# Graph layer on one core: second operands of VectorE's products, ranks and scan in PSUM, and TensorE's row tiles nine tiles later

## The edit

- `reset2`, `vals2` and `rank2` are views of two PSUM banks that the earlier stage has left. From group 10 on `values` reads its second operand (the packed indices and weights) from `vals2`, filled by one copy for each group; `hot` reads the ranks from `rank2`, where `quad` now writes them (a copy brings them to `rankf`); the scan of `ranks` reads the resets from `reset2` and is cut into four.
- TensorE's portions of row tiles are taken 9 tiles later (`LAG`) and VectorE's selection matrices 5 tiles later (`SLAG`), in four portions instead of three. On TensorE `above(g + 1)` comes after `total(g)`, on ScalarE `front(g + 1)` after `runs_out(g - 1)` and the first portion.

```diff
-        ewf = carve(EC)
-        packf = carve(EC)
+        packew = carve(2 * EC)
+        packf, ewf = packew[:, 0:EC], packew[:, EC:2 * EC]
...
+        reset2 = bank[3][:, 0:25 * HS]
+        vals2 = bank[4][:, 0:2 * GC].rearrange("p (v j) -> p v j", j=GC)
+        rank2 = bank[4][:, 2 * GC:3 * GC]
...
-        def share(g):
-            lo, hi = early[g]
-            cuts = [lo, lo + (hi - lo) // 4, lo + (hi - lo) * 5 // 8, hi]
-            return [range(cuts[i], cuts[i + 1]) for i in range(3)]
+        LAG, SLAG = 9, 5
+
+        def share(g, late):
+            lo, hi = (max(0, n - late) for n in early[g])
+            cuts = [lo + (hi - lo) * i // 4 for i in range(5)]
+            return [range(cuts[i], cuts[i + 1]) for i in range(4)]
...
             def values(g, h):
...
+                    w = vals2[:, i, h * HC:(h + 1) * HC] if g > G1 + 1 else t[:, g * GC + h * HC:g * GC + (h + 1) * HC]
                     m = v.tensor_tensor(hot_v[h][:, :, i, :],
                                         flags4[k][:, :, h, 1:HS].rearrange("p b j -> p j b"),
-                                        t[:, g * GC + h * HC:g * GC + (h + 1) * HC].unsqueeze(2).broadcast_to([P, HC, NB]),
-                                        ALU.mult)
+                                        w.unsqueeze(2).broadcast_to([P, HC, NB]), ALU.mult)
...
             def ranks(g):
...
-                step(v.tensor_tensor_scan(run, reset, flags[k], 0.0, ALU.mult, ALU.add))
+                if g <= G1 + 1:
+                    step(v.tensor_tensor_scan(run, reset, flags[k], 0.0, ALU.mult, ALU.add))
+                else:
+                    for lo in range(0, 2 * NB, 25):
+                        n = min(25, 2 * NB - lo) * HS
+                        m = v.tensor_tensor_scan(run[:, lo * HS:lo * HS + n], reset2[:, 0:n], flags[k][:, lo * HS:lo * HS + n],
+                                                 0.0, ALU.mult, ALU.add)
+                    step(m)
...
             def quad(g):
+                at = rank2 if g > G1 + 1 else rankf[:, g * GC:(g + 1) * GC]
                 dve.wait_ge(s_quad, g + 1)
...
+                if g > G1 + 1:
+                    v.tensor_copy(rankf[:, g * GC:(g + 1) * GC], rank2)
 
             def hot(g, h):
...
+                r = rank2[:, h * HC:(h + 1) * HC] if g > G1 + 1 else rankf[:, g * GC + h * HC:g * GC + (h + 1) * HC]
+                v.tensor_tensor(hot_s[h], r.unsqueeze(2).broadcast_to([P, HC, RUN]),
                                 iota1[:, 0:RUN].unsqueeze(1).broadcast_to([P, HC, RUN]), ALU.is_equal).then_inc(s_hs, 1)
...
             for g in range(2, NG):                      # VectorE
-                tiles = share(g) if g >= G1 else [()] * 3
+                tiles = share(g, SLAG) if g >= G1 else [()] * 4
...
                 select1(tiles[0])
+                if g > G1 + 1:
+                    step(v.tensor_copy(vals2, packew.rearrange("p (v n) -> p v n", v=2)[:, :, g * GC:(g + 1) * GC]))
                 values(g, 0)
                 steps(g - 1, 4, 5)
+                select1(tiles[1])
                 values(g, 1)
-                select1(tiles[1])
                 steps(g, 0, 1)
                 quad(g)
                 hot(g, 0)
+                select1(tiles[2])
                 steps(g, 1, 2)
                 hot(g, 1)
...
-                select1(tiles[2])
+                select1(tiles[3])
             place(NG - 1)
-            select1(range(EARLY, EARLY + 6))
+            select1(range(EARLY - SLAG, EARLY + 6))
...
             for g in range(G1 + 1, NG):                 # ScalarE
-                if g + 1 < NG:
-                    front(g + 1)
                 runs_out(g - 1)
-                for ns in share(g):
+                for i, ns in enumerate(share(g, LAG)):
                     evac(ns)
+                    if i == 0 and g + 1 < NG:
+                        front(g + 1)
...
             for g in range(G1, NG):                     # TensorE
-                tiles = share(g)
-                if g + 1 < NG:
-                    above(g + 1)
+                tiles = share(g, LAG)
                 segment1(tiles[0])
                 quads(g)
                 total(g)
+                if g + 1 < NG:
+                    above(g + 1)
                 segment1(tiles[1])
                 put(g, 0)
+                segment1(tiles[2])
                 put(g, 1)
-                segment1(tiles[2])
-            segment1(range(EARLY, EARLY + 6))
+                segment1(tiles[3])
+            segment1(range(EARLY - LAG, EARLY + 6))
```

More of the change, by code:

```diff
@@ L787, in quad @@
             def quad(g):
+                at = rank2 if g > G1 + 1 else rankf[:, g * GC:(g + 1) * GC]
                 dve.wait_ge(s_quad, g + 1)
-                step(v.tensor_reduce(rankf[:, g * GC:(g + 1) * GC],
-                                     bank[1 + 4 * (g % 2)][:, F:F + P].rearrange("p (q j) -> p j q", j=GC), AX.X, ALU.add))
+                step(v.tensor_reduce(at, bank[1 + 4 * (g % 2)][:, F:F + P].rearrange("p (q j) -> p j q", j=GC), AX.X, ALU.add))
+                if g > G1 + 1:
+                    v.tensor_copy(rankf[:, g * GC:(g + 1) * GC], rank2)
             def hot(g, h):
@@ L794, in hot @@
                     dve.wait_ge(s_put, g * 2 + h - 1)
-                v.tensor_tensor(hot_s[h],
-                                rankf[:, g * GC + h * HC:g * GC + (h + 1) * HC].unsqueeze(2).broadcast_to([P, HC, RUN]),
+                r = rank2[:, h * HC:(h + 1) * HC] if g > G1 + 1 else rankf[:, g * GC + h * HC:g * GC + (h + 1) * HC]
+                v.tensor_tensor(hot_s[h], r.unsqueeze(2).broadcast_to([P, HC, RUN]),
                                 iota1[:, 0:RUN].unsqueeze(1).broadcast_to([P, HC, RUN]), ALU.is_equal).then_inc(s_hs, 1)
@@ L929, in _ @@
                     decode1(0, CH * T1, 0)
+                    step(v.tensor_copy(reset2, reset[:, 0:25 * HS]))
                 ranks(g)
@@ L1339, in _ @@
             for g in range(G1 + 1, NG):
-                if g + 1 < NG:
-                    front(g + 1)
                 runs_out(g - 1)
-                for ns in share(g):
+                for i, ns in enumerate(share(g, LAG)):
                     evac(ns)
+                    if i == 0 and g + 1 < NG:
+                        front(g + 1)
             runs_out(NG - 1)
-            evac(range(EARLY, NT1))
+            evac(range(EARLY - LAG, NT1))
             def main(b):
```

## What the kernel has to compute

```python
def gnn(x, src, dst, edge_weight, W, a1, a2):       # x is layernormed; N = 6250, E = 106250
    support = x @ W                                  # 256 x 256
    r_D = sigmoid(support @ a2)
    gated = r_D * support
    msg = gated[dst] * edge_weight[:, None]
    out = segment_sum(msg, src, num_segments=6250)
    sumnorm = segment_sum(edge_weight * r_D[dst, 0], src, num_segments=6250)
    out = out / sumnorm[:, None]
    l_D = softplus(out @ a1)
    return elu(maximum(out, 0) + l_D * minimum(out, 0))

x = x + gnn(layernorm(x), ...)
x = x + ffn(layernorm(x), ...)                       # slice attention, 8 heads; not touched by the change
```

## Where the time went without the edit

| | |
|---|---|
| three runs, median (lowest to highest) | 1981.91 us (1961.7 to 1987.82) |
| the profiled execution's own time | 1968.47 us |
| span of its trace | 1966.7 us |
| PE, TensorE matmuls | 1332.6 us busy (68%) |
| DVE, VectorE | 1065.1 us busy (54%) |
| POOL, GpSimd | 1076.5 us busy (55%) |
| ACT, ScalarE | 372.2 us busy (19%) |
| granted TensorE clock, mean | 0.782 of full speed |

### One profiled run, no edit

The page is one execution under the profiler, slowest core; times in us unless marked ns, Lnnn a source line. Parts: engine busy times, 40 slices in busy tenths (PEclk is TensorE's granted clock), DMA queues, the critical chain, the costliest instruction groups (busy, mean ns, idle before and its releaser), DMA issues.

```text
span 1966.7 us, 20706 instructions
## 1 busy us (share of the span) xinstructions
PE 1332.6 (68%) x5891; PEld 968.3 (49%) x5891; DVE 1065.1 (54%) x2667; ACT 372.2 (19%) x1196; POOL 1076.5 (55%) x956
## 2 busy tenths in 40 slices
PE   4476766676667776565667666676766767667599
PEld 3365654555455555442445444444444445444487
DVE  8855475756476565522564554645555464554322
ACT  0144420000000000000222222222222222222233
POOL 0101028888888888756665666666565666663000
PEclk9788777777777776776777787878878877787699
DMA  6011122232333222373333333333333333332012
GB/s 201 8 40 35 36 39 73 70 87 73 86 82 81 77 78 78 92 100 94 94 91 90 94 91 95 91 93 93 90 97 89 94 92 91 95 91 59 25 59 72
DMA packets 120864, 158.15 MB, mean 80 GB/s; under 512 B 57903, under 2 KB 90307, under 8 KB 120764
## 3 DMA queue, kind: packets, MB, share of 16 engines
q0 software_dynamic: 44528, 119.20, 22.9%
q1 hardware_dynamic: 69180, 31.29, 6.4%
q10 hardware_dynamic: 7056, 6.45, 1.0%
HBM read 134.88 MB, written 21.98 MB: 80 GB/s over the span
## 4 chain that ended last, share of the span: by engine, by line
PE 29%; DVE 26%; another core or an unknown queue 13%; issue 12%; POOL 10%; DMA 7%; ACT 2%; SPq 1%; DVEq 0%; POOLq 0%; ACTq 0%
PE bank L1438 27%; POOL rows L612 8%; DVE S L1075 6%; DMA rows<-gated_rows_dram,lg 3%; POOL sorted_edges_dram L600 2%; DVE lg L1101 2%; DVE hm L1096 2%; PE bank L1488 1%; DVE big L764 1%; DMA gated_rows_dram<-S 1%; DMA res<-in_x_dram 1%; DVE big L795 1%; DVE lg L1109 1%; DVE neg L1113 1%
## 5 line engine op out<-in xcount | busy, mean ns | idle before, releaser
L1438 PE MATMUL bank<-rows,S 128*128 128x257 f32 (+1 forms) x2254 | 660.3, 436 | 172.8 <-DMA rows<-gated_rows_dram,lg 137.4
L689 POOL DMA_INDIRECT rows<-gated_rows_dram,ring_i x599 | 576.1, 962 | 351.1 <-PE bank L1438 177.7
L1438 PEld LDWEIGHTS bank<-rows,S 128*128 128x128 f32 x2254 | 458.8, 216 | 344.2 <-DMA rows<-gated_rows_dram,lg 206.2
L612 POOL DMA_INDIRECT rows<-gated_rows_dram,lg x294 | 386.8, 1315 | 94.7 <-issue 82.6
L1438 PE MATMUL bank<-big 128*98 128x80 f32 (+2 forms) x1740 | 224.2, 299 | 91.0 <-DVE big L795 50.9
L1438 PEld LDWEIGHTS bank<-big 128*98 128x98 f32 (+1 forms) x1740 | 217.2, 217 | 103.0 <-issue 101.6
L600 POOL DMA_INDIRECT sorted_edges_dram<-big,idx x52 | 112.6, 2166 | 275.4 <-ACT big L1260 172.7
L1086 DVE TENSOR_TENSOR ag<-bank,ovr 128x257 f32<-128x257 f32 x49 | 20.9, 427 | 419.3 <-remote 224.3
L1488 PE MATMUL bank<-ident,xn 128*128 128x128 f32 x98 | 33.7, 448 | 279.5 <-ACT xn L1367 153.5
L1075 DVE TENSOR_SCALAR S<-iota,lof,srec 128x128 f32<-128x128 f32 x637 | 173.3, 355 | 12.6 <-PE bank L1438 12.6
L1488 PEld LDWEIGHTS bank<-ident,xn 128*128 128x128 f32 x98 | 14.2, 203 | 299.9 <-ACT xn L1367 164.7
(11 more groups left out here) (217 smaller groups left out, 1364.7 us busy)
## 6 DMA issues: line engine op xcount, KB each, us to landing
rows<-gated_rows_dram,ring_i POOLq DMA_INDIRECT x599
gated_rows_dram<-S SPq DMA_DIRECT2D x49, 128.5 KB, 2.7
overflow_sums_dram<-ovr ACTq DMA_DIRECT2D x49, 128.5 KB
ovr<-overflow_sums_dram SPq DMA_DIRECT2D x49, 128.5 KB
res<-in_x_dram SPq DMA_DIRECT2D x1, 6144.0 KB
out_dram<-S SPq DMA_DIRECT2D x48, 128.0 KB, 1.7
rows<-gated_rows_dram,lg POOLq DMA_INDIRECT x294
sorted_edges_dram<-big SPq DMA_DIRECT2D x2, 514.5 KB, 7.7
```

What stands on the lines that cost most here:

```text
L612: pool.indirect_dma_start(rows[:, turn(n), :], None, gtab[:, :], bass.IndirectOffsetOnAxis(ap=ring1[:, n:n + 1], axis=0)).then_inc(s_row[t ...
L689: pool.indirect_dma_start(rows[:, slot(b, u), :], None, gtab[:, :], bass.IndirectOffsetOnAxis(ap=ring_i[:, b // CH % 2, n:n + 1], axis=0)) ...
L1438: return nc.tensor.matmul(o, l, r, start=start, stop=stop, skip_group_check=True)
```

## On the chip

Faster: a run takes 4.2% less time than it did.

| | before | changed |
|---|---|---|
| median of the runs | 1974.99 us | 1891.68 us |
| lowest to highest | 1961.7 to 1987.82 us | 1879.57 to 1902.45 us |
| ratio, 95% interval | | 0.958 (0.948 to 0.967) |
| profiled execution, its own time | 1968.47 us | 1893.33 us |
| span of its trace | 1966.7 us | 1891.5 us |

The table has four runs of each kernel; the fourth run of the kernel before, 1968.06 us, brings its median from 1981.91 to 1974.99 us.

A forecast was written before the change was run, and what follows sets the result against it. The prediction took the sort's chain through GpSimd's held gathers as the bound: 32.3 - 5.75 - 2.48 = 24.1 us a group, likeliest 25.5 to 26. Saving 16 x 6.5 us, less some 4 at the end, turned 1982 into 1880 us (1838 to 1940).

The forecast's parts named there:

- GpSimd is held by operands in SBUF: In the sort, GpSimd's gathers were read as held up while VectorE reads both operands from SBUF.
- the two long gathers of one group: GpSimd gathers of 6.70 us beside the products of `values` and 3.43 us in the scan's stretch, against 0.95 us alone.
- The sum: Period of one sort group: 32.3 - 5.75 - 2.48 = 24.1 us.
- the two holds: Time of the two long gathers above 0.95 us: 5.75 and 2.48 us, taken off a sort group's period.
- the wait for fresh gathers: TensorE waits behind the slow gather, 8.54 us of the chain; tiles nine later were to end this for the sort's products.
- The likeliest period: Sort group expected at 25.5 to 26 us, saving 16 x 6.5 = about 105 us over the groups using PSUM.
- TensorE's load: TensorE busy 25.0 us of 33 at granted clock 0.71, close to being the bound; with it holding 29 us, 1930 us.
- The price of the change on VectorE: Two copies and three more scan starts on VectorE, about 1.5 us a group by estimate.
- the strongest way to a slower kernel: VectorE's work itself holds gathers, PSUM and four scans lengthen it, ring stays full: 33 us a group, 1995 us; slower 0.04.
- The end: After the last sort group TensorE has nine tiles more to catch up, some 4 us, part of them hidden.

## Looking back

### Why the prediction was right in size and only partly in its reason

1891.7 us were measured for 1880 us forecast, 4.2% faster than before.

**The main cause.** Before the change GpSimd, which prepares the indirect DMAs of the sort and of the row gathers, was the bound of the sort: in a stretch of 240 us it was busy for 199 us and in the fixed gaps of 0.30 us for the rest, and VectorE's operations with two operands in SBUF held it for about 8.6 us of each group of 32 us. The change gives that time back (mean gather 1.37 to 0.99 us, mean send 2.40 to 1.10 us), and, by the later row tiles and the new orders, takes away about half of the waiting that would else stand in its place. It needs both. With the PSUM operands alone the kernel took 1974.5 us (1.003 of before), with the later tiles and orders alone 1988.5 us (1.006), with both 1891.7 us (0.958).

**That GpSimd is held by operands in SBUF** was right, and so was the size: the two long gathers of one group gave 8.23 us, and with the PSUM operands alone 16 gathers and two sends took 8.6 us less on the mean. Beside VectorE's four products a gather took 6.70 us before, and 0.94 us beside two of them after. With the products' operand alone put back in SBUF the mean gather rose from 0.99 to 1.15 us and one run took 1918.5 us. The Trainium skill, "SBUF — State Buffer", section "Who interferes with whom", says that a VectorE instruction with two SBUF inputs contends with a GpSimd instruction that reads SBUF. The trace agrees: the gathers, whose row indices lie in SBUF, took 6.70 us beside two such inputs and 0.94 us beside one. The same section reports a probe in which a `tensor_tensor` did not stall DMAs; here it held indirect DMAs up, 6.70 us for 0.95, and the measurement decides.

**The sum gave the whole gain to the operands, and that step failed.** It took the two holds, 5.75 and 2.48 us, off the time of one group, 32.3 us, as if nothing stood behind GpSimd. With the operands alone the holds went, the mean gather was 1.00 us, and the time of a group did not move (31.9 us): GpSimd was idle for 70.2 us in 240 us ahead of its sends of sorted values to DRAM, for which TensorE and ScalarE delivered too late. The prediction gave the later tiles one sentence and no term of the sum, and the new orders none. Only with them does the freed time count: the idle time ahead of the sends is 70.2 us in the old order, 41.7 us with the new orders but without the later tiles (1941.0 us, 0.978 of before), 5.5 us with all. Some of it moved ahead of the gathers, so that GpSimd's whole idle time went from 107 over 97 to 81 us.

**The later tiles were given the wrong work.** They were to spare TensorE the wait for fresh gathers, 53.4 us in 240 before. With the PSUM operands alone that wait was gone already, and with the later tiles and orders alone it was still 48.4 us: it came from the held gathers. What they did bring is the shorter idle time ahead of the sends, 41.7 to 5.5 us, and an earlier start of the sort's last groups (below).

**TensorE's gaps were not foreseen.** Wherever ranks and scan were read from PSUM, the multiplications of the one-hot operands on TensorE showed more gaps that end in no wait for any other engine: from 15.0 to 62.0 us in 240 us with the PSUM operands alone, and 51.4 us with both parts where the later tiles and orders alone had none. They take back part of what GpSimd gives. Whether they come from the PSUM operands or from GpSimd's faster gathers, which come with them, is not shown.

**The likeliest period, 25.5 to 26 us, was too short.** A group takes 27.3 us over three groups in the middle, and the last 16 groups took 27.9 us on average after 32.0 us before (445.8 and 511.7 us from ScalarE's copy of group nine to that of the last group): 66 us gained and not 105. That the time still came within 12 us of the forecast is luck in part: 16 us that were not in the sum lie ahead of the copy of group nine, which came at 317.11 instead of 333.19 us, and the median of before is now 1975.0 and not 1981.9 us. The later tiles bring the 16 us, since TensorE then has only 7 row tiles in its program for group nine instead of 16: this copy came at 311 to 322 us in the five kernels with them and at 333 to 337 us in the three without. GpSimd now waits 4.5 us a group ahead of gathers, for ring slots that TensorE has to free. TensorE's load was named as near to being the bound; with half of the matmuls of the one-hot operands left out the kernel took 1882.6 us in one run, 0.5% less, so this load alone is not the bound. No engine is full by its busy time (20 us of 27.3 us on TensorE and VectorE, 23.6 us with its fixed gaps on GpSimd). But TensorE waited for a semaphore for only 5.3 us of 240; its gaps that end in no wait are 62.3 us, so work and gaps together fill nearly all of its time. A round of waits between the engines, with TensorE's gaps in it, is the likeliest reading of the 27.3 us; it is not shown.

**The price of the change on VectorE** was put down at 1.5 us a group, and the strongest way to a slower kernel rested in part on slow PSUM reads. The price was about 0.6 us: two copies of 0.22 and 0.19 us and 0.15 us more for the scan in four pieces. The products' reads from PSUM cost nothing: a product took 1,530 ns before and 1,532 ns after. The Trainium skill, "VectorE: DVE Perf Modes", section "Why PSUM operands drop a tier", says that any PSUM operand rules out the modes that read one tensor through both ports; no run here shows a loss from that, since these times were the same from either memory.

**The end** cost somewhat more than forecast: the last copy of the sort is 82.0 us earlier and the span 75.2 us shorter, so about 7 us are given back behind the sort; some 4 us had been put down for it, part of them hidden.

What stays open is what TensorE's gaps are and which wait comes last in a group. With a quarter of the gathered bytes they were 35.0 us and the time stayed where it was (1898.4 us in one run). With the products' operand back in SBUF they were 60.4 us, so that operand is not their cause. The ranks and the scan in PSUM, and the pace of GpSimd's gathers, were not tried by themselves.

### What to carry to other kernels

Where GpSimd issues indirect DMAs back to back, look in the timeline for issues that last as long as a VectorE operation with two SBUF operands; one operand in PSUM takes the hold away, and here it made no product of VectorE slower. Before counting the freed time as gain, ask what the freed engine waits for next: here the next wait was as long as the hold. New orders of TensorE and ScalarE took part of it away, and more distance between GpSimd's gathers and TensorE's use of them another part. A change of two parts is not the sum of its parts: here 1.003 and 1.006 make 0.958.

### What the runs showed of the hardware

- VectorE's products of 784 elements took 1,530 ns with the broadcast operand in SBUF and 1,532 ns with it in PSUM; `hot`, of 1,280 elements, 1,488 and 1,485 ns.
- Operations in which both operands stay in SBUF hold GpSimd even in the changed kernel, as the gather of 1.51 us beside the product of 1.02 us in `counts` (L796) and the flags of 0.97 us (L756) shows (timeline of the changed kernel):

```profile
621.85 1.02 DVE L796 TENSOR_TENSOR big<-big 128x1568 bf16<-128x1568 bf16 x1
622.79 0.97 DVE L756 TENSOR_TENSOR big<-big 128x1568 bf16<-128x1568 bf16 x1
...
623.06 1.51 POOL L616 DMA_INDIRECT rows<-gated_rows_dram,lg  x1 [0.30 <-issue]
```

- TensorE showed single put matmuls some 0.7 or 1.4 us apart with nothing in the profile to wait for, as here with the PSUM operands alone; the granted clock was 1.00 (2.4 GHz) from 602 to 605 us and 0.50 (1.2 GHz) from 608 to 611 us, so the gaps began before it fell (fence below). In the same kernel the products that wait for the second of the two puts started at 621.01 us, 7.4 us after that put's last matmul ends in the trace (613.61 us); why is not shown:

```profile
603.68 0.42 PE L1453 MATMUL bank<-big 128*98 128x80 f32 x3 [1.02 <-issue]
...
605.14 0.40 PE L1453 MATMUL bank<-big 128*98 128x80 f32 x3 [1.05 <-issue]
...
606.56 0.29 PE L1453 MATMUL bank<-big 128*98 128x80 f32 x1 [1.01 <-issue]
```
